# Scaling of weight chunks folded into their split, one half of x moved to VectorE, and stage one reordered, in a fused condition and expert kernel

### What is the reference?

```python
def _L0_cond_ref(x, W, A, Bm, scalings, adapter_idx):      # x: (16, 256, 512) float32
    H = jnp.einsum('btd,od->bto', x, W)
    xa = jnp.einsum('btd,brd->btr', x, A[adapter_idx])      # rank 16, 8 adapters
    delta = jnp.einsum('btr,bor->bto', xa, Bm[adapter_idx])
    return H + delta * scalings[adapter_idx][:, None, None]

def _L0_ffn_ref(x, W_router, We_gate, We_up, We_down, Ws_gate, Ws_up, Ws_down):
    # E = 8, TOP_K = 2, DE = 352, DS = 704
    shared = jax.nn.silu(x @ Ws_gate) * (x @ Ws_up) @ Ws_down
    scores = jax.nn.softmax(x @ W_router, axis=-1)
    topk_vals, topk_idx = jax.lax.top_k(scores, TOP_K)
    ...
    h = jax.nn.silu(jnp.einsum('td,edh->eth', xf, We_gate)) * jnp.einsum('td,edh->eth', xf, We_up)
    y_all = jnp.einsum('eth,ehd->etd', h, We_down)
    routed = jnp.einsum('etd,te->td', y_all, combine)
    return routed.reshape(b, s, d) + shared

out = x + _L0_ffn_ref(_L0_cond_ref(x, ...), ...)
```

### What does the change do?

The scaled copy of a weight chunk is no longer written. The activation that makes the high half and the subtraction that makes the low half both read the unscaled chunk and apply the scale. The high half of x is written by VectorE inside the function that finds its scale. The inverses of the scales are taken once for whole tables after stage one, where each step took two before; until then the tables hold the exponents. On ScalarE the sum of a chunk comes ahead of the copy of the turned h. On TensorE the router and the transposes of h follow the matmuls of h and of the low rank part, where they came first. The start of x's high half on ScalarE ahead of the first weights (its step -2) is gone with that function.

```diff
@@ -214,7 +214,7 @@
         s_wld = sems("s_wld_gate", "s_wld_up", "s_wld_down")
         s_pad, s_wsum, s_war = sems("s_pad", "s_wsum", "s_war")
         s_wex, s_wiv, s_wsc = sems("s_wex", "s_wiv", "s_wsc")
-        s_wss, s_whi, s_wfree = sems("s_wss", "s_whi", "s_wfree")
+        s_whi, s_wfree = sems("s_whi", "s_wfree")
 
         s_r, s_rd, s_re, s_m16, s_rmm, s_rcp = sems("s_r", "s_rd", "s_re", "s_m16", "s_rmm", "s_rcp")
 
@@ -688,25 +688,15 @@
                                      accum_out=small[:, 12 + c % 2:13 + c % 2]).then_inc(s_wsum, 1)
 
             def split_w(c, i):
-                a.wait_ge(s_wss, tval(c, i, 1))
+                a.wait_ge(s_wsc, tval(c, i, 1))
                 a.nop(nofuse=True)
                 dst, src = w_views(c, i, HI)
-                nc.scalar.activation(dst, src, ACT.Copy).then_inc(s_whi, 1)
+                nc.scalar.activation(dst, src, ACT.Copy, scale=small[:, 8 + c % 2:9 + c % 2]).then_inc(s_whi, 1)
 
             def copy_ht(h, hpar):
 
                 a.wait_ge(s_fth, h + 1)
                 nc.scalar.activation(ht[hpar], p_fth, ACT.Copy).then_inc(s_fht, 1)
-
-            def high_x(c, i):
-
-                a.wait_ge(s_xsc, tval(c, i, 1))
-                if c == 0:
-                    a.wait_ge(s_meta0, 16)
-                if c >= 2:
-                    a.wait_ge(s_tx, tval(c, i, -1))
-                nc.scalar.activation(x16[:, c % 2, HI, :], xrow[:, c % 2, :], ACT.Copy,
-                                     scale=small[:, 2 + c % 2:3 + c % 2]).then_inc(s_xhi, 1)
 
             def copy_xt(c, i):
 
@@ -735,25 +725,22 @@
                 nc.scalar.activation(hturn[:, :, :, :], p_th, ACT.Copy).then_inc(s_ht, 1)
 
             def step(c, i=None):
-                if 0 <= c + 2 < T:
-                    high_x(c + 2, i)
                 if 0 <= c + 1 < T:
                     copy_xt(c + 1, i)
                 if 0 <= c - 1 < T:
                     high_h(c - 1, i)
                 if scaled_chunk(c) is not None:
                     split_w(scaled_chunk(c), i)
+                if summed_chunk(c) is not None:
+                    sum_w(summed_chunk(c), i)
                 if 0 <= c - 2 < T:
                     copy_hturn(c - 2, i)
-                if summed_chunk(c) is not None:
-                    sum_w(summed_chunk(c), i)
 
 
             a.wait_ge(s_cw, 16)
             w_src = stage[:, :, :].rearrange("p b n -> p (b n)")
             nc.scalar.activation(cw[:, :, HI, :], w_src[:, 0:KD * D].rearrange("p (k d) -> p k d", k=KD), ACT.Abs,
                                  accum_out=small[:, 8:9]).then_inc(s_csum, 1)
-            step(-2)
 
             a.wait_ge(s_pc, 2)
             for k, (bank, hi, _, part) in enumerate(split_pairs):
@@ -838,25 +825,26 @@
                 V.tensor_scalar(xam[:, :], p_xa, col(lmask, tval(c // 2, i, 0, 3)), None,
                                 ALU.mult).then_inc(s_xam, 1)
 
-            def scale_x(c, i):
+            def split_x(c, i):
 
                 n = tval(c, i, 1)
                 b = c % 2
+                ex = col(xinv, tval(c, i))
                 v.wait_ge(s_xld[b], tval(c // 2, i, 1, 3) * 16)
                 row_max(small[:, 0:1], xrow[:, b, :]).then_inc(s_xmx, 1)
                 v.wait_ge(s_xmx, n)
-                exponent(small[:, 1:2], small[:, 0:1]).then_inc(s_xex, 1)
+                exponent(ex, small[:, 0:1]).then_inc(s_xex, 1)
                 v.wait_ge(s_xex, n)
-                scale_from(small[:, 2 + b:3 + b], small[:, 1:2]).then_inc(s_xsc, 1)
-                inverse(col(xinv, tval(c, i)), small[:, 1:2]).then_inc(s_xiv, 1)
-                v.wait_ge(s_xiv, n)
-
-            def low_x(c, i):
-
-                v.wait_ge(s_xhi, tval(c, i, 1))
-                V.scalar_tensor_tensor(out=x16[:, c % 2, LO, :], in0=xrow[:, c % 2, :],
-                                       scalar=small[:, 2 + c % 2:3 + c % 2], in1=x16[:, c % 2, HI, :],
-                                       op0=ALU.mult, op1=ALU.subtract).then_inc(s_xlo, 1)
+                scale_from(small[:, 2 + b:3 + b], ex).then_inc(s_xsc, 1)
+                v.wait_ge(s_xsc, n)
+                if c == 0:
+                    v.wait_ge(s_meta0, 16)
+                if c >= 2:
+                    v.wait_ge(s_tx, tval(c, i, -1))
+                V.tensor_scalar(x16[:, b, HI, :], xrow[:, b, :], small[:, 2 + b:3 + b], None, ALU.mult).then_inc(s_xhi, 1)
+                v.wait_ge(s_xhi, n)
+                V.scalar_tensor_tensor(out=x16[:, b, LO, :], in0=xrow[:, b, :], scalar=small[:, 2 + b:3 + b],
+                                       in1=x16[:, b, HI, :], op0=ALU.mult, op1=ALU.subtract).then_inc(s_xlo, 1)
 
             def low_h(c, i):
 
@@ -869,28 +857,22 @@
                 hi, src = w_views(q, i, HI)
                 lo, _ = w_views(q, i, LO)
                 v.wait_ge(s_whi, tval(q, i, 1))
-                V.tensor_tensor(lo, src, hi, ALU.subtract).then_inc(s_wfree, 1)
+                V.scalar_tensor_tensor(out=lo, in0=src, scalar=small[:, 8 + q % 2:9 + q % 2], in1=hi,
+                                       op0=ALU.mult, op1=ALU.subtract).then_inc(s_wfree, 1)
 
             def scale_w(q, i):
 
                 kind, e = chunk(q, i)
                 nw = tval(q, i, 1)
                 v.wait_ge(s_war, nw)
-                exponent(small[:, 8:9], small[:, 14 + q % 2:15 + q % 2]).then_inc(s_wex, 1)
+                ex = winv[:, kind, e:e + 1] if isinstance(e, int) else winv[:, kind, ds(e, 1)]
+                exponent(ex, small[:, 14 + q % 2:15 + q % 2]).then_inc(s_wex, 1)
                 v.wait_ge(s_wex, nw)
-                scale_from(small[:, 9:10], small[:, 8:9]).then_inc(s_wsc, 1)
-                inv = winv[:, kind, e:e + 1] if isinstance(e, int) else winv[:, kind, ds(e, 1)]
-                inverse(inv, small[:, 8:9]).then_inc(s_wiv, 1)
-                v.wait_ge(s_wsc, nw)
-                _, src = w_views(q, i, HI)
-                V.tensor_scalar(src, src, small[:, 9:10], None, ALU.mult).then_inc(s_wss, 1)
-                v.wait_ge(s_wiv, nw)
+                scale_from(small[:, 8 + q % 2:9 + q % 2], ex).then_inc(s_wsc, 1)
 
             def step(c, i=None):
-                if 0 <= c + 2 < T:
-                    low_x(c + 2, i)
                 if 0 <= c + 3 < T:
-                    scale_x(c + 3, i)
+                    split_x(c + 3, i)
                 if 0 <= c - 1 < T:
                     low_h(c - 1, i)
                 if 0 <= c + 1 < T:
@@ -964,6 +946,11 @@
                 step(c)
 
 
+            v.wait_ge(s_wsc, QN)
+            inverse(winv[:, :, :], winv[:, :, :]).then_inc(s_wiv, 1)
+            inverse(xinv[:, :], xinv[:, :]).then_inc(s_xiv, 1)
+            v.wait_ge(s_wiv, 1)
+            v.wait_ge(s_xiv, 1)
             V.tensor_scalar(hinv, hinv, rexp[:, 1, 0:1], None, ALU.mult).then_inc(s_hcon, 1)
             v.wait_ge(s_hcon, 6)
             by_b = [P, B, TPB]
@@ -1241,14 +1228,14 @@
                 pe.matmul(p_h[b], xam[:, :], lbt[:, :], start=False, stop=True).then_inc(s_h, 1)
 
             def step(c, i=None):
-                if 0 <= c - 3 < T:
-                    router(c - 3, i)
-                if 0 <= c - 2 < T:
-                    transpose_h(c - 2, i)
                 if 0 <= c < T:
                     cond(c, i)
                 if 0 <= c + 1 < T:
                     low_rank(c + 1, i)
+                if 0 <= c - 2 < T:
+                    transpose_h(c - 2, i)
+                if 0 <= c - 3 < T:
+                    router(c - 3, i)
                 if 0 <= c + 2 < T:
                     transpose_x(c + 2, i)
```

### Where does the old version spend its time?

The page is one execution under the profiler, slowest core; times in us unless marked ns, Lnnn a source line. Parts: engine busy times, 40 slices in busy tenths (PEclk is TensorE's granted clock), DMA queues, the critical chain, the costliest instruction groups (busy, mean ns, idle before and its releaser), DMA issues. The chain is left out here.

```text
span 1111.6 us, 24923 instructions
## 1 busy us (share of the span) xinstructions
PE 1034.6 (93%) x7843; PEld 638.8 (57%) x7844; DVE 582.3 (52%) x1489; ACT 591.6 (53%) x811; POOL 357.0 (32%) x494
## 2 busy tenths in 40 slices
PE   4998989779999799999999999999999999999993
PEld 3655555445565466666666666666666555665651
DVE  4799999678545233333333333333335555555552
ACT  4899999743333255555555555555554333433331
POOL 1011111002775212121121111211206776776662
PEclk8999999889999899999999999999999999999997
DMA  4566566401322222222222222222224544544440
GB/s 136 190 192 214 191 213 196 140 29 62 78 64 53 68 77 88 82 75 94 76 85 85 75 88 82 75 94 75 85 86 142 166 147 142 176 154 142 138 145 29
DMA packets 66810, 125.84 MB, mean 113 GB/s; under 512 B 13928, under 2 KB 24312, under 8 KB 66776
## 3 DMA queue, kind: packets, MB, share of 16 engines
q1 hardware_dynamic: 50280, 78.29, 21.5%
q0 software_dynamic: 16496, 47.10, 14.5%
HBM read 86.81 MB, written 38.55 MB: 113 GB/s over the span
## 5 line engine op out<-in xcount | busy, mean ns | idle before, releaser
L1300 PE MATMUL ps<-wg,low 128*128 (+1 forms) x1080 | 326.4, 314 | 1.2 <-ACT low L699 1.2
L1300 PE MATMUL ps<-wu,low 128*128 (+1 forms) x1080 | 326.1, 314 | 0.0
L1346 PE MATMUL ps<-wd,at 128*128 (+3 forms) x1215 | 287.3, 382 | 1.5 <-ACT at L788 1.5
L1134 DVE SCALAR_TENSOR_TENSOR low<-ps,cu,low 128x352 f32<-128x352 f32 x135 | 78.8, 584 | 395.2 <-ACT low L795 393.1
L797 ACT ACTIVATE low<-low,fsm 128x352 f16<-128x352 f32 x135 | 79.4, 588 | 246.8 <-DVE fsm L832 246.8
L1346 PEld LDWEIGHTS ps<-wd,at 128*128 128x128 f16 (+1 forms) x1215 | 117.3, 98 | 133.3 <-issue 11.1
L788 ACT ACTIVATE at<-ps 128x768 f16<-128x768 f16 x135 | 109.5, 811 | 142.7 <-PE ps L1329 142.7
L1307 PE MATMUL ps<-wu,low 128*128 (+1 forms) x540 | 163.4, 313 | 0.0
L1307 PE MATMUL ps<-wg,low 128*128 (+1 forms) x540 | 163.2, 313 | 0.0
L1300 PEld LDWEIGHTS ps<-wg,low 128*128 128x128 f16 x1080 | 106.1, 98 | 54.9 <-ACT low L699 1.4
L1300 PEld LDWEIGHTS ps<-wu,low 128*128 128x128 f16 x1080 | 106.2, 98 | 53.2
(11 more groups left out here) (172 smaller groups left out, 1309.5 us busy)
## 6 DMA issues: line engine op xcount, KB each, us to landing
y_dram<-route SPq DMA_DIRECT2D x71, 256.0 KB, 2.0
wu<-in_x_dram SPq DMA_DIRECT2D x32, 256.0 KB, 2.7
h_dram<-h SPq DMA_DIRECT2D x32, 256.0 KB, 2.0
low<-h_dram SPq DMA_DIRECT2D x32, 256.0 KB, 3.5
acc<-in_x_dram SPq DMA_DIRECT2D x32, 256.0 KB, 3.5
stage<-in_L_ffn_We_gate_dram SPq DMA_DIRECT2D x8, 704.0 KB, 4.3
stage<-in_L_ffn_We_up_dram SPq DMA_DIRECT2D x8, 704.0 KB, 4.5
out_dram<-acc POOLq DMA_DIRECT2D x21, 256.0 KB
```

What stands on the lines that cost most here:

```text
L1134: V.scalar_tensor_tensor(out=act[:, :], in0=p_u[s.par], scalar=col(cu, s.n), in1=act[:, :], op0=ALU.mult, op1=ALU.mult).then_inc(s_a, 1)
L1300: pe.matmul(dst[s.par], ht[s.hpar][:, HI, k, :], weights(w, s, e, k, wh), start=(k == 0 and wh == HI), stop=False)
L1346: mm = pe.matmul(p_y[prev.par], at[0:rows, prev.par, a_, k, :], weights(wd, prev, e, k, b_)[0:rows], start=(m == 0), stop=(m == len(parts) ...
```

### How long did it take before?

| | |
|---|---|
| median of 3 runs | 1112.33 us (1110.97 to 1113.1) |
| profiled execution, own time | 1113.37 us |
| span of the profiled execution | 1111.6 us |
| TensorE busy, whole span | 1034.6 us (93%) |
| VectorE busy, whole span | 582.3 us (52%) |
| ScalarE busy, whole span | 591.6 us (53%) |
| from 60 to 150 us: TensorE, VectorE, ScalarE, GpSimd busy of 90 us | 79.51, 82.08, 84.62, 11.29 us |
| from 60 to 150 us: granted TensorE clock, DMA share, GB/s | 1.00, 0.63, 201 |
| from 300 to 340 us: TensorE busy of 40 us | 40.00 us |

### What happened to the run time?

The kernel now needs 1.6% less time.

The changed kernel takes 1094.08 us (median of 4 runs, 1092.79 to 1095.65) against 1112.39 us of the kernel before on the same chip: a ratio of 0.9838, with a 95% interval of 0.9821 to 0.9855.

The account below looks back on a forecast made before the run. It took a ring through ScalarE and VectorE as stage one's limit, then TensorE: 0.5 us in about 30 steps saves 15 us, with end delays roughly offset except 0.4 us, giving 1097.5 us, range 1093 to 1103.

Parts of the forecast that it names:

- The ring through ScalarE and VectorE: Stage one: chain of scaling, high half, turned h copy, sum and reduction sets the pace, 5.99 us a step.
- the 5.99 us: Stage one before the change: one step, from a chunk's exponent at 186.59 to the next one's at 192.58.
- ScalarE relieved by 0.7 us to about 5.2: Stage one: ScalarE loses x's high half, 0.71 us in each step, and needs about 5.2 us.
- The orders cover the reduction's latency: Stage one: copies of xt, h and turned h, between a chunk's sum and its split, cover the GpSimd reduction.
- TensorE sets the new step: Stage one: after the change TensorE sets the step, 5.99 us less 0.65 idle giving 5.34, taken as 5.5.
- the padding: Stage one's step: 5.34 us raised to 5.5 for imperfect packing.
- The end of stage one: Last router matmuls perhaps 2 us later, table inverses about 0.4 us more, dropped scalings giving back about as much as the delay.
- The late copy: End of stage one: last turned h copy behind the last chunk's sum, which awaits a load; perhaps 2 us lost.
- the give-back: End of stage one: scalings gone from the last three chunks return about as much as the perhaps 2 us delay.
- the 15 us: Stage one's total gain: 0.5 us in each of about 30 steps.
- The prediction's other side: Stage one: VectorE's serial x work becomes a ring over 6 us, late router adds 3: 1116 us; slower 0.03.

### Why was the prediction right, and where its steps were wrong?

**The main cause.** Before the change VectorE set the pace of stage one, and the change took work and a wait off it. With the scaling of the weight chunks in place put back alone, the changed kernel takes 1115.67 us instead of 1094.08, and TensorE waits 0.8 us a step for VectorE. In the kernel before, cutting x's low half on VectorE to 16 of 512 columns brought 1112.1 us down to 1103.57, while cutting x's high half on ScalarE likewise brought nothing (1112.45 us); both leave out part of the computation. Per step VectorE lost the pass in place (0.95 us) and two inverses (0.15 each), and gained the high half of x (0.49) and 0.06 in the subtraction. Its busy time fell by 17.6 us over stage one's steps, and those steps from 185.2 to 164.7 us.

**The ring through ScalarE and VectorE: wrong as the limit.** The prediction said that the chain of scaling, split, copy of the turned h, sum and reduction sets the 5.99 us. It is as long as the step, but one of its links was stretched by VectorE. The waits of the kernel before, from 60 to 200 us, and its timeline (one reduction and the subtraction beside it):

```profile
DVE small L819 <- POOL small L520: 5.6, 23, 0.2
```

```profile
154.28 1.61 DVE L872 TENSOR_TENSOR wg<-stage,wg 128x1408 f32 x1
...
155.21 0.90 POOL L520 PARTITION_ALL_REDUCE small<-small  x1 [5.34 <-ACT wu L687]
```

The reduction ends at 156.11, 0.22 us after the subtraction at 155.89, and takes 0.90 us where 0.35 is enough. So in this window VectorE never waited for ScalarE, only 0.24 us a step for a reduction that it held up itself. With VectorE's low half of x cut to 16 columns, the mean step, from one reduction on GpSimd to the next, fell from 6.17 to 5.80 us, although none of the chain's own pieces had been touched. The traces show the hold again and again: reductions that start while a subtraction is well under way end 0.20 to 0.23 us after it, unless their own 0.35 us run longer. In the changed kernel, from 59 us on, all but one start before or with the subtraction and take 0.35 us; the one at 162.13 began 0.01 us after its subtraction and took 1.87 us. The Trainium skill, page "SBUF — State Buffer", section "SBUF: two separate sides", has this as an exclusive lock between VectorE and GpSimd when a VectorE instruction reads two operands from SBUF and GpSimd reads too: whichever starts first holds it for its whole instruction. The traces agree where the subtraction starts first. Where the reduction does, they differ: in the changed kernel subtractions of 128x1408 that began 0.09 to 0.33 us into a reduction took the usual 1.67 or 1.68 us, no longer than the one that held a reduction up. Starts within 0.02 us of each other went either way.

**ScalarE relieved by 0.7 us to about 5.2: right that it was needed, a little low in size.** With x's high half put back on ScalarE alone the kernel takes 1102.54 us, and ScalarE is busy all 120.00 us from 60 to 180, at a mean step of 5.80 us. So the gain takes both: VectorE relieved, and ScalarE too. The same window of the changed kernel (TensorE, its weight loads, VectorE, ScalarE, GpSimd):

```profile
60.00:180.00 120.00, 119.08 (x1197) 75.88 (x1195) 112.97 (x223) 118.43 (x135) 9.22 (x22) 1.00 0.70 230
```

ScalarE is busy 118.43 of 120 us at a mean step of 5.40, so it needs about 5.3 us, hardly less than TensorE.

**The orders cover the reduction's latency: right in kind, for another engine.** The prediction had the copies of xt, h and turned h between a chunk's sum and its split hide the reduction. With the orders of ScalarE and TensorE both put back the kernel takes 1100.07 us, so 12.0 us of the gain come without them and 6.0 with them. In that trace VectorE waits 0.34 us a step behind held reductions, and the step is 0.30 us longer. That this wait is the cause is read from the trace; no run took the hold away alone. Half of the reordering is worse than none: with TensorE's new order and ScalarE's old one it takes 1108.25 us.

**TensorE sets the new step: right that it is full, but it is not alone, and the padding was the mis-sized term.** The prediction took TensorE's own work, a step of 5.99 us less 0.65 us of idle time, for 5.34 us and padded it to 5.5. TensorE is busy in 164.42 of 165.40 us, the mean step of its stretch is 0.66 us shorter (20.5 / 31; 0.64 without the 0.75 us of work that only moved behind it), and the mean step between reductions is 5.40 us. Without the padding the term would have been 19.5 us instead of 15, for the 20.5 measured. The 5.99 us itself was one of the shorter steps; their mean was 6.17. From 60 to 180 us VectorE waits for others 0.5 us and ScalarE idles 1.57 us, so both tie with TensorE (0.92 us idle); no run tells which of the three would give way first.

**The end of stage one: too small.** The prediction had about 2 us lost by the last chunk's sum ahead of the last copy of the turned h, as much given back by the scalings that are gone, and 0.4 us for two inverses of whole tables. The late copy is as forecast: it stands behind a wait of 3.34 us for the last chunk's load, and TensorE's transposes for the first slot start 5.4 us after their own load was issued instead of 3.3, 2.1 us later. The inverses take 0.17 us each and stand behind the first matmul of the slots (208.87 against 205.7 us). The stretch to the first slot grew by 2.0 us net, from 12.4 to 14.4. With both orders old it was 10.8 us: 1.6 us less than before the change, about the give-back, and 3.6 us less than in the changed kernel. Of these 3.6 us the late copy has 2.1 and the moved transposes and router of one tile 0.75; the rest was not traced. The start came 0.6 us later, which the prediction had left out, but the starts of the eight traces scatter by 2.1 us and no run ties this to the change.

**The sum.** 20.5 us in the steps for 15, less 2.6 us at both ends for 0.4: two errors that partly cancel, and a time 3.4 us below the forecast. That the wrong ring did no harm has a reason: the 15 us were sized by TensorE's idle time, 0.65 us a step, which is there to be won whichever engine holds TensorE up. The prediction's other side, VectorE slowed to above 6 us a step by its serial work on x, did not come about; it did come with the scaling in place left where it was (6.28 us in the mean).

### What carries over to other kernels?

An engine that never waits for another one is the limit, even when another is busier: count its own short links and the waits that it causes itself as its work. A pass that only multiplies by a scale can ride on the next operations that read the data (here 0.95 us traded for 0.09 on one engine and 0.06 on the other). When orders are changed on two engines, look at the two ends of the loop and at each order without the other, since they may only pay together.

### What did the runs show of the hardware?

- A reduction over the partitions of one column on GpSimd took 0.35 us when it began just before VectorE's subtraction of two operands in SBUF. When it began under it, it ended 0.20 to 0.23 us after the subtraction, unless its own 0.35 us ran longer; the longest took 1.87 us. Under the subtraction for the low half of h, which reads one operand from PSUM, it took 0.35 us (at 91.96 in the changed kernel, with that subtraction from 91.67 to 92.41).
- Occupancy pointed to the wrong engine. From 60 to 150 us ScalarE was busy 84.62 us and VectorE 82.08, yet VectorE was the limit: 0.24 us a step went to the held reduction, and most of the rest to its own chain of operations on single columns, each waiting for the one before (0.15 us operations that start 0.19 us apart). The Trainium skill, page "Perfetto Trace Analysis", section "Identifying the Most-Contended Engine", takes the engine of highest occupancy as the one to optimize. Here 0.4 us a step off ScalarE gave nothing and 0.5 us a step off VectorE gave 8.5 us, so the measurement decides for the engine without outside waits.
- On VectorE the scaled cast of 128x512 from float32 to float16 took 487 ns, on ScalarE 710 ns.
